# A recommender tower of three interaction layers: 29 of 45 tiles split instead of 28, smaller operations, new orders on every engine, longer lead-in matmuls

## The diff under test

The list of operations is cut anew. Split tiles per chunk go from 28 (layers 2, 15, 11) to 29 (3, 17, 9), plain tiles from 17 to 16. In operations of VectorE per chunk: five dve products of two tiles, each with a low part, become seven (three of one tile in layer 0, four of two tiles in layer 1); nine plain products become eleven; the six pool products of three tiles, the two halves and the two sums stay. All lists of the engines, the maps' order and the gathers' places are new. The lead-in matmuls go from 20 and 24 to 26 and 38. For the first chunk all four shifts of layer 0 are loaded together, ahead of the second map. To make room in the buffers, the dense weights of the MLP share a tensor with the transposed rows.

```diff
-L0_LOADS, L0_LOADS_FIRST, L0_LOADS_REST = 6, 12, 12
+L0_LOADS, L0_LOADS_FIRST, L0_LOADS_REST = 6, 12, 6
...
 F0a = Op("plain", 0, 0, 0, 1)
-D0a = Op("dve", 0, 0, 1, 2)
-F0b = Op("plain", 0, 0, 3, 1)
-F0c = Op("plain", 0, 0, 4, 3)
+D0a = Op("dve", 0, 0, 1, 1)
+F0b = Op("plain", 0, 0, 2, 1)
+D0b = Op("dve", 0, 0, 3, 1)
+F0c = Op("plain", 0, 0, 4, 1)
+D0c = Op("dve", 0, 0, 5, 1)
+F0d = Op("plain", 0, 0, 6, 1)
 D1a = Op("dve", 1, 0, 0, 2)
-P1a = Op("pool", 1, 0, 2, 3)
-F1a = Op("plain", 1, 0, 5, 1)
-P1b = Op("pool", 1, 0, 6, 3)
-D1b = Op("dve", 1, 1, 0, 2)
-P1c = Op("pool", 1, 1, 2, 3)
-D1c = Op("dve", 1, 1, 5, 2)
-F1b = Op("plain", 1, 1, 7, 3)
+D1b = Op("dve", 1, 0, 2, 2)
+P1a = Op("pool", 1, 1, 0, 3)
+F1a = Op("plain", 1, 1, 3, 1)
+D1c = Op("dve", 1, 1, 4, 2)
+P1b = Op("pool", 1, 1, 6, 3)
+F1b = Op("plain", 1, 1, 9, 1)
+D1d = Op("dve", 1, 0, 4, 2)
+P1c = Op("pool", 1, 0, 6, 3)
 E1 = Op("half", 1, 0, 9, 1)
 P2a = Op("pool", 2, 0, 0, 3)
-F2a = Op("plain", 2, 0, 3, 1)
-F2b = Op("plain", 2, 0, 4, 3)
+F2a = Op("plain", 2, 0, 3, 3)
+F2b = Op("plain", 2, 0, 6, 3)
 P2b = Op("pool", 2, 1, 0, 3)
-D2a = Op("dve", 2, 0, 7, 2)
-F2c = Op("plain", 2, 1, 3, 2)
-P2c = Op("pool", 2, 1, 5, 3)
-F2d = Op("plain", 2, 1, 8, 2)
+F2c = Op("plain", 2, 1, 3, 1)
+F2d = Op("plain", 2, 1, 4, 2)
+P2c = Op("pool", 2, 1, 6, 3)
+F2e = Op("plain", 2, 1, 9, 1)
 E2 = Op("half", 2, 0, 9, 1)
...
-        FIRST_U, FIRST_V, REST_U, REST_V = slice(1, 2), slice(1, 4), slice(0, 1), slice(0, 1)
+        FIRST_U, FIRST_V, REST_U, REST_V = slice(0, 1), slice(0, 4), slice(1, 2), None
...
             # VectorE
             for c in STEPS:
+                product(c - 1, F2c)
+                product(c - 1, F2d)
+                product(c, D1a)
+                product(c - 1, P2c)
+                low(c, D1a)
+                product(c - 1, F2e)
+                product(c, E1)
                 product(c, D1b)
-                product(c, P1c)
+                product(c, P1a)
+                product(c, F1a)
                 low(c, D1b)
                 product(c, D1c)
+                product(c, P1b)
+                low(c, D1c)
                 product(c, F1b)
+                product(c + 1, F0a)
+                product(c, D1d)
+                product(c, P1c)
+                low(c, D1d)
+                product(c + 1, D0a)
+                low(c + 1, D0a)
+                sums2(c - 1)
                 sums01(c - 1)
-                low(c, D1c)
-                product(c + 1, F0a)
-                product(c + 1, D0a)
-                sums2(c - 1)
-                low(c + 1, D0a)
                 product(c + 1, F0b)
+                product(c + 1, D0b)
                 product(c + 1, F0c)
+                low(c + 1, D0b)
+                product(c + 1, D0c)
+                product(c + 1, F0d)
+                product(c, E2)
                 product(c, P2a)
+                low(c + 1, D0c)
                 product(c, F2a)
                 product(c, F2b)
                 product(c, P2b)
-                product(c, D2a)
...
-                    keep_warm(20)
+                    keep_warm(26)
...
-                    keep_warm(24)
+                    keep_warm(38)
...
             # TensorE
             for c in STEPS:
-                matmuls(c, P1c)
-                matmuls(c + 1, F0a)
+                matmuls(c - 1, D1d)
+                matmuls(c - 1, P1b)
+                matmuls(c - 1, F1b)
+                matmuls(c - 1, P1c)
+                matmuls(c, F0a)
+                matmuls(c, F0b)
+                matmuls(c, D0b)
+                matmuls(c, F0c)
...
+                matmuls(c, D0a)
+                matmuls(c, F0d)
+                matmuls(c, D0c)
+                matmuls(c - 1, F2a)
+                matmuls(c - 1, F2b)
+                matmuls(c - 1, P2a)
+                matmuls(c - 1, F2d)
+                matmuls(c - 1, F2c)
+                matmuls(c - 1, P2b)
+                matmuls(c - 1, E2)
+                matmuls(c, E1)
+                matmuls(c - 1, F2e)
+                matmuls(c, D1a)
+                matmuls(c - 1, P2c)
                 transpose(c + 2)
+                matmuls(c, F1a)
+                matmuls(c, D1b)
+                matmuls(c, P1a)
+                matmuls(c, D1c)
```

More of the change, by code:

```diff
@@ L36 @@
 T1, T2 = M1 // P, M2 // P
-DENSE = 16
+DENSE, DENSE_AT = 16, 96
 BATCH_CHUNKS = 7
@@ L93 @@
-MAPS = ((2, 0, 0), (2, 1, 0), (1, 1, 1), (1, 0, 1))
-READS = ((3, 1, 0, "straight", 2, "summed"), ("straight", 1, 3, 0, 2, "summed"))
+L0_UV = {F0a: (0, 0), D0a: (0, 1), F0b: (0, 2), D0b: (1, 1), F0c: (1, 2), D0c: (1, 3), F0d: (0, 3)}
+PRODUCTS = ((F2c, -1), (F2d, -1), (D1a, 0), (P2c, -1), (F2e, -1), (E1, 0), (D1b, 0), (P1a, 0), (F1a, 0), (D1c, 0),
+            (P1b, 0), (F1b, 0), (F0a, 1), (D1d, 0), (P1c, 0), (D0a, 1), (F0b, 1), (D0b, 1), (F0c, 1), (D0c, 1),
+            (F0d, 1), (E2, 0), (P2a, 0), (F2a, 0), (F2b, 0), (P2b, 0))
@@ new lines @@
+CASTS = ((D1a, 0), (P2c, -1), (D1b, 0), (P1a, 0), (D1c, 0), (P1b, 0), (D1d, 0), (P1c, 0), (D0a, 1), (D0b, 1),
+         (D0c, 1), (P2a, 0), (P2b, 0))
+POOL_LOWS = ((P2a, -1), (P2b, -1), (P2c, -1), (P1a, 0), (P1b, 0), (P1c, 0))
+DVE_LOWS = ((D1a, 0), (D1b, 0), (D1c, 0), (D1d, 0), (D0a, 1), (D0b, 1), (D0c, 1))
+MATMULS = ((D1d, -1), (P1b, -1), (F1b, -1), (P1c, -1), (F0a, 0), (F0b, 0), (D0b, 0), (F0c, 0), (D0a, 0), (F0d, 0),
+           (D0c, 0), (F2a, -1), (F2b, -1), (P2a, -1), (F2d, -1), (F2c, -1), (P2b, -1), (E2, -1), (E1, 0), (F2e, -1),
+           (D1a, 0), (P2c, -1), (F1a, 0), (D1b, 0), (P1a, 0), (D1c, 0))
@@ L96 @@
+MAPS = ((1, 1, 0), (2, 0, 0), (2, 1, 0), (1, 0, 1))
+READS = (("straight", 1, 0, "summed", 3, 2), ("straight", 2, 1, "summed", 0, 3))
 STEPS = range(-3, CHUNKS + 3)
@@ L176, in build @@
         wt12 = sb("wt12", [P, 2 * M1 + T1 * M2])
-        wt1d = sb("wt1d", [DENSE, M1])
         wt3 = sb("wt3", [P, T2])
@@ L181, in build @@
         bt2 = sb("bt2", [P, T2])
-        dense_y = sb("dense_y", [33, BATCH])
+        dense_y = sb("dense_y", [DENSE_AT + DENSE, BATCH])
         ident = sb("ident", [P, P])
@@ L186, in build @@
         xg = sb("xg", [P, K, GATHERS, D])
-        xt = sb("xt", [HALF, 2, 2, E, B])
+        xt_wt1d = sb("xt_wt1d", [DENSE_AT + DENSE, M1])
         lx = sb("lx", [ROWS0, 2, N])
@@ L201, in build @@
         h2 = sb("h2", [P, T2, NB])
-        dense = dense_y[0:DENSE, :]
+        dense = dense_y[DENSE_AT:, :]
+        wt1d = xt_wt1d[DENSE_AT:, :]
+        xt = xt_wt1d[0:HALF, :].rearrange("p (a h e b) -> p a h e b", a=2, h=2, e=E)
         y = dense_y[32:33, :]
@@ L262, in build @@
         w0b = flat(zs[0:ROWS0, 1])[:, 0:(SPLITS[0] + PLAINS[0]) * S]
-        MLP = [(wt1, "wt1"), (wt1d[:], "wt1d"), (wt2, "wt2"), (wt3[:], "wt3"), (bt1[:], "bt1"), (bt2[:], "bt2"),
+        MLP = [(wt1, "wt1"), (wt1d, "wt1d"), (wt2, "wt2"), (wt3[:], "wt3"), (bt1[:], "bt1"), (bt2[:], "bt2"),
                (dense, "dense")]
@@ L371, in _ @@
                     l0_fields(sp, 0, r, rows, FIRST_V, l0_first)
-            for r in range(ROT):
-                for rows in PARTS:
-                    l0_fields(sp, 0, r, rows, REST_V, l0_loaded)
             sp.wait_ge(l0_loaded, 16 * L0_LOADS_REST)
@@ L429, in _ @@
             for c in STEPS:
-                low(c - 1, P2c)
-                low(c, P1a)
-                low(c, P1b)
+                low(c - 1, P2a)
                 if c >= 0:
                     gather(c + 3, range(0, 1))
+                low(c - 1, P2b)
+                if c >= 0:
+                    gather(c + 3, range(1, 2))
+                low(c - 1, P2c)
+                if c >= 0:
+                    gather(c + 3, range(2, 3))
+                low(c, P1a)
+                if c >= 0:
+                    gather(c + 3, range(3, 4))
+                low(c, P1b)
                 low(c, P1c)
                 if c >= 0:
[L437 to L441, removed]
+                    gather(c + 3, range(4, 10))
         @block.vector
@@ L665, in _ @@
                     mlp(*MLP_AT[c, 1])
-                matmuls(c + 1, F0b)
+                matmuls(c, D0a)
[12 more added lines that the diff above has]
+                matmuls(c - 1, P2c)
                 transpose(c + 2)
[L668 to L671, removed]
+                matmuls(c, F1a)
+                matmuls(c, D1b)
+                matmuls(c, P1a)
+                matmuls(c, D1c)
                 if (c, 3) in MLP_AT:
@@ L674, in _ @@
                     mlp(*MLP_AT[c, 3])
[L675 to L689, removed]
             mlp(BATCHES - 2, PIECES - 2)
@@ L824, in _ @@
             for c in STEPS:
[L825 to L834, removed]
+                maps_turned(1, c, 1)
                 if (c, 1) in MLP_AT:
                     mlp(*MLP_AT[c, 1])
-                maps_turned(2, c, 3)
-                maps_turned(2, c, 0)
-                high(c, P2a)
-                maps_turned(2, c, 2)
[L841 to L851, removed]
+                maps_turned(1, c, 0)
+                high(c, D1a)
+                summed0(c)
```

(23 more changed lines are left out.)

## The program it belongs to

```python
def _L0_rec_ref(x, W0, W1, W2, b0, b1, b2):      # x: [1024, 39, 16]
    h, outs = x, []
    for i, S in enumerate([128, 128, 128]):
        Wr = Ws[i].reshape(39, h.shape[1], S)
        out = relu(einsum('bfd,bgd,fgs->bsd', x, h, Wr) + bs[i][None, :, None])
        if i != 2:
            h, direct = out[:, :S // 2], out[:, S // 2:]
        else:
            direct = out
        outs.append(direct)
    return sum(concatenate(outs, axis=1), axis=-1)

e = stack([tbl_f[ids[:, f]] for f in range(39)], axis=1)
z = _L0_rec_ref(e, W0, W1, W2, b0, b1, b2)
h = concatenate([z, dense_ctx], axis=1)
h = maximum(h @ W_top1 + b_top1, 0.0)
h = maximum(h @ W_top2 + b_top2, 0.0)
y = h @ W_top3
```

## Where the time went without the edit

| what | value |
|---|---|
| time, median of 3 | 1263.17 us (1261.58 to 1263.68) |
| the profiled execution: time, span | 1262.86 us, 1261.0 us |
| TensorE matmul, busy | 1217.4 us (97%) |
| VectorE, busy, instructions | 1126.9 us (89%), 933 |
| GpSimd, busy | 1012.4 us (80%) |
| ScalarE, busy, instructions | 782.2 us (62%), 903 |
| lead-in matmuls (L583), 44 of two instructions | 12.3 us |
| chain that ended last | PE 90%, ACT 4%, issue 2%, DMA 2%, POOL 1% |

### One profiled run, no edit

One profiled execution on the slowest core, in us unless ns is written; L12 is line 12 of the kernel. 1 busy time (PEld: TensorE's weight loads), 2 busy tenths in 40 slices (PEclk: granted clock), 3 DMA queues, 4 the chain that ended last, 5 costly groups with the idle time before them and its releaser, 6 DMA issues.

```text
span 1261.0 us, 13329 instructions
## 1 busy us (share of the span) xinstructions
PE 1217.4 (97%) x4276; PEld 772.1 (61%) x4276; DVE 1126.9 (89%) x933; ACT 782.2 (62%) x903; POOL 1012.4 (80%) x519
## 2 busy tenths in 40 slices
PE   2799999999999999999999999999999999999988
PEld 2566666665666666666666666666666666665655
DVE  2589999999999999999999999999999999999773
ACT  1466666676665667666566766666776656676552
POOL 7678888888888888888888888888888888883543
PEclk9799999999999999999999999999999999999999
DMA  6875666665556655556665555676565667654400
GB/s 170 164 144 108 124 134 137 118 109 112 110 107 133 137 110 105 108 106 124 136 136 116 95 107 104 132 137 133 86 117 103 115 134 135 113 107 102 89 1 1
DMA packets 79504, 143.59 MB, mean 114 GB/s; under 512 B 45634, under 2 KB 51130, under 8 KB 75211
## 3 DMA queue, kind: packets, MB, share of 16 engines
q1 hardware_dynamic: 68235, 139.55, 55.4%
q0 software_dynamic: 10240, 2.64, 2.1%
q10 hardware_dynamic: 960, 0.55, 0.2%
HBM read 138.43 MB, written 4.26 MB: 113 GB/s over the span
## 4 chain that ended last, share of the span: by engine, by line
PE 90%; ACT 4%; issue 2%; DMA 2%; POOL 1%; ACTq 0%; DVE 0%; SPq 0%; DVEq 0%; POOLq 0%
PE acc L616 34%; PE acc L627 17%; PE acc L628 16%; PE acc L629 16%; PE acc L610 3%; ACT hb L736 2%; DMA xa<-x_rows 1%; PE misc L651 1%; PE misc L646 1%; PE misc L645 1%; POOL xg L405 1%; DMA lx<-x_rows 1%; PE misc L647 1%; ACT r L736 0%; ACT zh L733 0%
## 5 line engine op out<-in xcount | busy, mean ns | idle before, releaser
L415 POOL TENSOR_TENSOR zl<-zs,zh 128x1536 fp32r<-128x1536 f32 x192 | 672.9, 3505 | 141.6 <-ACT zh L733 140.2
L616 PE MATMUL acc<-zp,wp 128*128 128x512 f32 (+1 forms) x1088 | 513.3, 598 | 13.6 <-ACT r L736 8.5
L627 PE MATMUL acc<-zh,ws 128*128 128x512 f32 (+1 forms) x896 | 429.6, 479 | 3.8 <-DVE zl L508 3.8
L405 POOL DMA_INDIRECT xg<-in_table,index x320 | 338.0, 1056 | 84.4 <-issue 80.6
L496 DVE TENSOR_TENSOR zs<-xa,hb 128x1536 f32<-128x1536 f32 x192 | 335.6, 1748 | 62.7 <-issue 50.0
L628 PE MATMUL acc<-zl,ws 128*128 128x512 f32 (+1 forms) x896 | 356.0, 397 | 0.0
L629 PE MATMUL acc<-zh,ws 128*128 128x512 f32 (+1 forms) x896 | 355.2, 396 | 0.0
L733 ACT CAST zh<-zs 128x1536 fp32r<-128x1536 f32 x192 | 283.0, 1474 | 112.0 <-DVE zs L496 87.1
L736 ACT ACTIVATE hb<-acc,bias 32x512 f32<-32x512 f32 (+1 forms) x384 | 248.4, 647 | 120.1 <-PE acc L629 112.4
L616 PEld LDWEIGHTS acc<-zp,wp 128*128 128x128 f32 (+1 forms) x1088 | 203.0, 191 | 181.9 <-issue 148.6
L733 ACT CAST zh<-zd 128x1024 fp32r<-128x1024 f32 (+1 forms) x160 | 162.5, 1016 | 203.4 <-DVE zd L501 187.0
(11 more groups left out here) (55 smaller groups left out, 256.6 us busy)
## 6 DMA issues: line engine op xcount, KB each, us to landing
xa<-x_rows SPq DMA_DIRECT2D x124, 640.0 KB, 17.1
ly<-x_rows SPq DMA_DIRECT2D x93, 320.0 KB
lx<-x_rows SPq DMA_DIRECT2D x93, 160.0 KB
xg<-in_table,index POOLq DMA_INDIRECT x320, 5.4
x_rows<-xt SPq DMA_DIRECT2D x64, 40.0 KB, 1.7
xa<-x_rows SPq DMA_DIRECT2D x8, 320.0 KB, 7.8
wt<-in_wt SPq DMA_DIRECT2D x2, 512.0 KB
xa<-in_w SPq DMA_DIRECT2D x1, 960.0 KB, 7.9
```

What stands on the lines that cost most here:

```text
L405: nc.gpsimd.indirect_dma_start(xg[:, c % K, m, :], None, io["table"], bass.IndirectOffsetOnAxis(index[:, c, m:m + 1].bitcast(U32), 0)).the ...
L415: nc.gpsimd.tensor_tensor(zl[:, slot, 0:op.tiles], zs[:, POOL_NO[op, c] % POOL_RING, 0:op.tiles], zh[:, slot, 0:op.tiles].bitcast(F32), AL ...
L616: last = nc.tensor.matmul(out, wp[layer][:, at + j, :], zp[0:rows, n % PLAIN_RING, j, :], start=(first and j == 0), stop=(final and j == o ...
L627: nc.tensor.matmul(out, low, zhj, start=(first and j == 0), stop=False)
```

## On the chip

Slower: a run takes 1.2% more time than it did.

The changed kernel takes 1278.53 us (median; 1273.59 to 1282.02) against 1263.43 us for the kernel before beside it: ratio 1.0118 [1.0083, 1.0154], slower. The profiled execution is its quickest one, 1273.59 us, so the trace shows less of the loss than the median does.

The account below looks back on a forecast made before the run. TensorE was taken to bound the kernel where the change acts, busy 460.00 of 460.00 us, with VectorE next and becoming the second full engine. Terms -5 + 3 - 3 = -5 us gave 1258 us, range 1247 to 1273 us.

Parts of the forecast that it names:

- TensorE -5: In each chunk one tile goes from plain (0.86 us) to split (0.70 us): 0.16 us x 32 = 5 us less.
- VectorE +3: VectorE's list per chunk: 2.05 us more against 1.9 us left, so 0.1 us x 32 = 3 us given back.
- lead-in -3: Before layer 1, fourteen more lead-in matmuls cover TensorE's 3.83 us idle gap and low clock (up to 5 us): 3 us taken.
- The stall: At D0a's low part, directly after its product with ScalarE's cast between: VectorE stalls an estimated 0.7 us.
- The added work: VectorE's new list has 35 operations, six more, and one more tile per chunk: 0.54 + 6 x 0.135 = 1.35 us.
- The fixed part of an operation: On VectorE, a second tile in an operation adds 0.54 us, so each operation's fixed part is 0.135 us.
- The rival that VectorE sets the pace: If 0.5 us of VectorE's idle time per chunk is unusable, chunks grow 16 us less the gains; slower had chance 0.32.

## Afterwards

### Why the prediction was wrong

Predicted were 1258 us (TensorE -5, VectorE +3, lead-in -3); measured were 1278.53, 1.2% slower. No term of the sum came out as written. Half of the loss lies in the steady chunks, half in the beginning.

**The main cause.** Cutting layer 0 into seven one-tile operations, in the new order, made VectorE and TensorE wait for one another in a ring, and a chunk without an MLP piece went from 36.40 to 37.17 us: with the smaller losses of the other chunks 7.8 us over 28 chunks. The way round is: VectorE ends the low part of D1d; TensorE can then do D1d, P1b, F1b, P1c and F0a; only then may VectorE write F0d, the fourth plain product of layer 0, into F0a's buffer of a ring of three; from there VectorE has 29.4 us of work without a wait to the next low part of D1d. The two parts sum to 7.74 + 29.43 = 37.17 us. Three results show it. In the changed kernel and in two more in which VectorE was relieved (a sum moved into its stall; on top of that, GpSimd's subtraction beside it shortened) the first part stayed 7.73 to 7.74 us and the pitch 37.17. The same kernel with layer 0 in five larger operations and 28 split tiles took 1033.8 us for the 28 chunks, against 1034.7 before and 1042.5 with the change. Three operations of TensorE put in another order, which shortens the first part and takes out no work, gave 0.19 us a chunk, 4.3 us over the 28 chunks (1272.77 us in the whole). VectorE's own list is the next limit, at 36.98 us. With VectorE relieved and the order changed together, 36.79 us remained, still with a wait at F0a's buffer. A ring of four buffers, the direct test, was not run.

**TensorE, forecast as 0.16 us x 32 less.** The price was right: a plain tile costs 0.86 us and a split one 0.70. But the step from a full engine to a saving held only where nothing else set the pace. In chunks without an MLP piece TensorE, 96% busy in the mean, waited 0.8 us for VectorE's first product of layer 2, a wait that the kernel before does not have there. In chunks with a piece it shows no such wait, and the saving still did not come: 37.23 against 37.20 us, because the same ring set the pace there (7.74 + 29.49 us). It came when the order was changed, 37.04. Reading one busy share over a stretch with a piece in nearly every chunk hid both. The Trainium skill, "Perfetto Trace Analysis", section "Identifying the Most-Contended Engine", says that the matmul busy share is not a good measure of how close TensorE is to its roofline. The trace of the changed kernel agrees so far that 459.54 of 460 us show as busy, and yet 0.2 us a chunk could be had by order alone.

**VectorE, forecast as 2.05 us more against 1.9 us left, so 0.1 us a chunk.** The difference is 0.15 us, not 0.1. The stall was well sized (0.7 forecast, 0.71 measured). The added work was not: 1.35 us forecast, 0.75 measured. The fixed part of an operation was taken from record lengths, and these overlap: one-tile products run back to back start 0.60 us apart although each record is 0.68 us long, two-tile ones 1.13 us apart at a length of 1.21. By the starts the sum is 0.53 + 6 x 0.07 = 0.95 us. Most of the rest is a product of layer 0 that ran 0.94 to 0.99 us in most chunks of the kernel before, in place of 0.68, because a subtraction of GpSimd held it; in the changed kernel it is free. With too much work forecast, the loss came out too small even so: the wrong step is the comparison itself. Idle time of an engine over a chunk was taken as a stock that any addition may draw on. The kernel before did have such slack: a stall of 1.14 us a chunk put into it cost 0.13% [0.02%, 0.25%]. In the changed one, what VectorE idles between D1d's low part and F0d is spent waiting for TensorE anyway: with the stall taken out there the time stayed (1.0124 against 1.0118), and a hold by GpSimd and a wait for a buffer took its place. The step that failed is to let the idle time of one engine stand for the pace, and to put the path through TensorE and the ring of buffers at nothing.

**The lead-in, forecast as -3 us.** The clock did rise, from 0.74 to 1.00 in 50 to 70 us, but the beginning became 4.1 us longer in the profiled run and 8.1 to 9.5 us in the five other traces that kept the new lead-in in its place. The 26 matmuls stand behind transposes that wait for a gather until 34.47 us; they run 8.66 us, layer 0 starts at 43.40, and VectorE's first product of layer 1 moves from 46.50 to 50.55 us, by the same 4 us. The rest begins at chunk 1's first product. In the profiled run it starts just before a subtraction of GpSimd and takes 0.68 us; in three of the five other traces it starts 0.2 to 0.7 us after one and takes 3.3 to 3.8 us, and in the other two it first waits 1.73 and 3.85 us for the load of its rows. The forecast priced the idle time that the matmuls fill, and not what stands behind them. Putting the lead-in ahead of the transposes did bring layer 1 forward, but a wait of 7.52 us for a load took the gain (1279.18 us). Why that load ends later, and whether the shorter lead-in alone would have given the 8 us back, was not settled.

**The rival that VectorE sets the pace, at about 1271 us.** This rival had the direction and the larger part of the steady mechanism: VectorE's own list alone comes to 36.98 of the 37.17 us. That its +8 us is the size of the steady loss is luck, since it counts on gains of 8 us that did not come. It lacked the loop through TensorE, by which VectorE can be relieved without any gain, and the longer beginning: +7.8, +8 to 9 and about -1 us make up the 15.

### What to carry to other kernels

Before adding small operations to an engine that is 95% full, follow one buffer round its ring: from the product that waits for a buffer, to the matmuls that free it, back to the product that these matmuls needed; the time round this way is a limit of its own, and no busy share shows it. When a removed stall gives nothing, look at what starts at the same distance as before (here 7.74 us three times): that distance is the limit. Read the pace of a repeated piece of work by the starts of one marked instruction, apart for each kind of chunk, and not from the mean of a long stretch.

### What the hardware showed that I had not expected

A VectorE product that reads two tensors in SBUF is held as long as a GpSimd subtraction that started earlier runs, and this shows as a longer record and not as a wait: 1.36 us in place of 0.68, ending 0.54 us after GpSimd's own end; at the beginning 3.82 us, when it started 0.21 us after the subtraction. Products of three tiles with a map in PSUM are not held: in the middle of the changed kernel they take 1746 ns beside such a subtraction and 1754 ns alone. The order of starts decides who pays: in the changed kernel's profiled run the product started at 63.87 and took 0.68 us, and the subtraction, from 63.88, was the long one:

```profile
63.88 4.04 POOL L417 TENSOR_TENSOR zl<-zs,zh 128x1536 fp32r<-128x1536 f32 x1 [0.16 <-ACT zh L749]
```

The Trainium skill, "SBUF — State Buffer", section "Who interferes with whom", says that a VectorE instruction with two SBUF inputs contends with a GpSimd instruction that reads SBUF, and that the order of issue decides which of the two blocks; the traces agree, with 3.82 us for the product that started second and 0.68 for the one that started first.

With the longer wait the clock was lower as well. In the kernel with only a sum moved, TensorE waited 5.45 us for the products behind the held one, and the stretch 70 to 77 us ran at 0.51, the lower of its two levels; in the changed kernel's profiled run, where it waited 2.10 us there, the stretch shows 1.00. Windows view, the kernel with the sum moved, then the changed one:

```profile
70.00:77.00 7.00, 5.58 (x13) 4.42 (x14) 5.84 (x6) 2.32 (x3) 4.85 (x2) 0.51 1.06 135
```

```profile
70.00:77.00 7.00, 7.00 (x26) 4.69 (x25) 6.53 (x8) 2.48 (x5) 6.08 (x4) 1.00 0.95 121
```
